# Attention products on tiles of TensorE's array: scores on 64 rows, value products in 32 columns

**Profiler page.** How to read it: one execution, slowest core, us unless ns; L and a number is a source line. 1 busy time by engine, 2 the same in 40 slices (tenths; PEclk the granted TensorE clock), 3 DMA queues, 4 the chain that set the end, 5 groups by cost and what they waited for, 6 DMA issues and landing times. The chain is left out here.

```text
span 3048.9 us, 36820 instructions
## 1 busy us (share of the span) xinstructions
PE 2478.2 (81%) x11672; PEld 971.7 (32%) x11672; DVE 2517.7 (83%) x3218; ACT 1440.5 (47%) x2428; POOL 2024.0 (66%) x1533
## 2 busy tenths in 40 slices
PE   5778878787878787777777788776998988989898
PEld 1222222121212221222212122113963547952632
DVE  4999999999999999999999998896755556832546
ACT  4444444454535444444444345333555534555465
POOL 6999999999999999989899888884200001200100
PEclk7999999999999999999999988888999989989999
DMA  4223132323231322233132221311000014200000
GB/s 136 79 76 91 56 96 61 91 61 91 61 91 62 86 76 76 86 102 96 56 94 59 80 79 51 89 56 63 1 0 1 1 55 118 61 4 0 1 0 11
DMA packets 89915, 187.29 MB, mean 61 GB/s; under 512 B 13009, under 2 KB 42577, under 8 KB 89105
## 3 DMA queue, kind: packets, MB, share of 16 engines
q1 hardware_dynamic: 89744, 185.23, 21.1%
HBM read 152.75 MB, written 32.42 MB: 61 GB/s over the span
## 5 line engine op out<-in xcount | busy, mean ns | idle before, releaser
L531 POOL TENSOR_TENSOR ssm_weighed<-ssm_state,ssm_c_rep 128x750 f32<-128x750 f32 (+2 forms) x960 | 1359.7, 1432 | 141.2 <-DVE ssm_state L473 119.6
L426 ACT ACTIVATE work<-work,a_neg 128x750 f32<-128x750 f32 (+2 forms) x960 | 784.2, 818 | 1008.3 <-PE work L269 1000.4
L269 PE MATMUL work<-ssm_stack,selector 96*128 96x512 bf16 (+3 forms) x2986 | 777.9, 344 | 447.9 <-DVE ssm_state L473 415.0
L473 DVE TENSOR_TENSOR_SCAN ssm_state<-work,ssm_dbx 128x750 f32<-128x750 f32 (+2 forms) x1022 | 1013.7, 1048 | 4.3 <-ACT work L426 3.9
L319 PE MATMUL ysum<-ssm_weighed,ssm_weights 128*64 128x375 f32 (+1 forms) x3584 | 840.1, 549 | 0.7 <-POOL ssm_weighed L531 0.7
L455 DVE TENSOR_TENSOR ssm_dbx<-work,ssm_b_rep 128x750 f32<-128x750 f32 (+2 forms) x640 | 552.8, 864 | 76.5 <-PE work L269 75.2
L269 PEld LDWEIGHTS work<-ssm_stack,selector 96*128 96x128 bf16 x2986 | 186.8, 98 | 1299.2 <-DVE ssm_state L473 837.9
L473 DVE TENSOR_TENSOR_SCAN ssm_state<-work,ssm_pool_dbx 128x187 f32<-128x187 f32 (+2 forms) x514 | 523.1, 1049 | 5.4 <-ACT work L426 5.4
L521 POOL TENSOR_TENSOR ssm_pool_dbx<-ssm_rows_in,ssm_b_rep 128x750 f32<-128x750 f32 (+2 forms) x320 | 458.5, 1433 | 14.1 <-DMA ssm_rows_in<-dx_rows 14.1
L319 PEld LDWEIGHTS ysum<-ssm_weighed,ssm_weights 128*64 128x64 f32 x3584 | 187.8, 143 | 300.1 <-issue 276.5
L799 POOL MEMSET atL3v<- 128x384 f32 x4 | 1.5, 421 | 135.8 <-POOLq L673 135.8
(11 more groups left out here) (435 smaller groups left out, 2730.7 us busy)
## 6 DMA issues: line engine op xcount, KB each, us to landing
ssm_rows_in<-dx_rows SPq DMA_DIRECT2D x512, 187.5 KB, 3.4
split<-ssm_part SPq DMA_DIRECT2D x60, 281.2 KB, 4.1
ssm_stack<-split SPq DMA_DIRECT2D x30, 562.5 KB, 6.8
ssm_rows_in<-dx_rows SPq DMA_DIRECT2D x44, 187.0 KB, 3.3
ssm_rows_in<-dx_rows SPq DMA_DIRECT2D x84, 93.5 KB, 2.7
skewL<-atL2pad SPq DMA_DIRECT2D x16, 282.0 KB, 3.1
dx_rows<-ssm_val SPq DMA_DIRECT2D x12, 375.0 KB, 3.8
atL2sh<-skewL SPq DMA_DIRECT2D x16, 280.5 KB, 3.1
```

Source lines behind the costliest of these rows:

```text
L269: mm = pe.matmul(work[:, start + a:start + b], selector[:, 128 * (k % 16):128 * (k % 16) + 128], stack[gr.i % 2][k // 16][:, 2 * h + t, a: ...
L426: act.activation(work[:, at:at + gr.width], work[:, at:at + gr.width], ACT.Exp, scale=a_neg[:, PAIRS * gr.layer + k:PAIRS * gr.layer + k + ...
L473: op = dve.tensor_tensor_scan(state[u % RING][:, a:a + gr.L], work[:, at + a:at + a + gr.L], source[:, a:a + gr.L], 0.0, ALU.mult, ALU.add)
L531: pool.tensor_tensor(weighed[u % PAST][:, 0:gr.width], state[u % RING][:, 0:gr.width], repeated(c_rep, gr, h), ALU.mult).then_inc(weighed_ ...
```

**Starting point.**

- median of 3 runs: 3055.35 us (3042.61 to 3058.89)
- profiled execution: 3050.73 us, its span 3048.9 us
- mean granted clock of TensorE in it: 0.934
- TensorE matmul busy: 2478.2 us (81%)
- TensorE weight load busy: 971.7 us (32%)
- VectorE busy: 2517.7 us (83%)
- ScalarE busy: 1440.5 us (47%)
- GpSimd busy: 2024.0 us (66%)
- DMA: 187.29 MB, mean 61 GB/s

**Task.**

```python
# L0: four heads of 16, output projection
qkv = jnp.einsum('bnc,oc->bno', x, W_qkv) + b_qkv
attn = jnp.einsum('bhnd,bhmd->bhnm', q, k) * SCALE
attn = jax.nn.softmax(attn, axis=-1)
out = jnp.einsum('bhnm,bhmd->bhnd', attn, v)
return jnp.einsum('bnc,oc->bno', out.transpose(0, 2, 1, 3).reshape(B, N, C), W_proj) + b_proj
# L1 and L3: the same with one head of 64 and no output projection
# L2: four heads, projection, and scores by position
content_score = jnp.einsum('bshd,bthd->bhst', q + u_bias, k)
pos_score = rel_shift(jnp.einsum('bshd,thd->bhst', q + v_bias, p))
score = (content_score + pos_score) / np.sqrt(D)
...
h = h + _L0_attn_ref(_layernorm(h, axis=-1), ...)
h = h + _L0_ffn_ref(_layernorm(h, axis=-1), ...)
# and so for L1, L2, L3
```

**Modification.** With `H` heads there are now `H` masks instead of two per head, and scores multiply the 64 rows of one half of the batch at a time, the halves alternating. Each (half, head) pair's value product writes `TILE` = 32 (L0, L2) or 64 (L1, L3) output partitions of its own, from as many columns of values; the two groups of heads lie behind each other in the output bank. The output projection becomes two accumulated products with rearranged weights. The position scores are tiled as the scores. In L1 and L3 the value projection shares the bank of queries and keys, with the waits that this takes. The weights of the attentions L2 and L3 move to a load of their own, which arrives during the phases before and is waited for in the norm ahead of L2.

```diff
-    def norm(self, src, dst, again=None, closing=None):
+    def norm(self, src, dst, again=None, closing=None, loaded=None):
...
+                if loaded:
+                    @block.sync
+                    def _(sp):
+                        sp.wait_ge(loaded, 16)
...
+        nb = 2
+        NE = NV // nb
+        TILE = 128 // NV
+        ROWS = D
         NI = 2 * G
         NH = NV * G
...
-            qz = [sb(f"q{p}", [128, NH, TOK]) for p in range(2)]
+            qz = [sb(f"q{p}", [128, H, TOK]) for p in range(2)]
             qs = [sb(f"qs{p}", [128, TOK]) for p in range(2)]
             ks = [sb(f"k{p}", [128, TOK]) for p in range(2)]
-            vz = [[sb(f"v{p}{t}", [128, NH * (128 + dh)]) for t in range(2)] for p in range(2)]
+            vz = [[sb(f"v{p}{t}", [128, NH, TILE]) for t in range(2)] for p in range(2)]
...
-            o_s = [sb(f"o{p}", [128, TOK]) for p in range(2)]
-            mask = sb("mask", [128, NH])
+            o_s = [sb(f"o{p}", [128, G, TOK]) for p in range(2)]
+            mask = sb("mask", [128, H])
             rscale = sb("rscale", [128, 1])
             bias = sb("bias", [128, 2])
-            nb = NV // 2
             S = [ps(f"S{p}", [128, nb, PIECE]) for p in range(2)]
             T = ps("T", [128, 2, PIECE])
-            O = ps("O", [128, PIECE])
+            O_bank = ps("O", [128, PIECE])
+            O = O_bank[:, 0:G * TOK].rearrange("p (g n) -> p g n", g=G)
             M = ps("M", [128, PIECE])
-            V = M if a["proj"] else ps("V", [128, PIECE])
+            V = M
             set_up, prepared, pos_proj = sem("set_up"), sem("prepared"), sem("pos_proj")
...
             def s_view(m, n):
-                return S[m % 2][0:n, :, 0:2 * TOK]
+                return S[m % 2][0:n, :, 0:NE * TOK]
+
+            def half(h):
+                return slice(ROWS * h, ROWS * h + ROWS)
...
-                                    for v in range(NV):
-                                        mm = pe.matmul(S[m % 2][0:n, v // 2, (v % 2) * TOK:(v % 2) * TOK + TOK],
-                                                       q_pos[p][:, QO[t]:QO[t] + n], pos_heads[:, g * NV + v, :],
-                                                       start=True, stop=True)
+                                    for e in range(NE):
+                                        for h in range(nb):
+                                            mm = pe.matmul(S[m % 2][0:n, h, e * TOK:e * TOK + TOK],
+                                                           q_pos[p][half(h), QO[t]:QO[t] + n], pos_heads[half(h), NE * g + e, :],
+                                                           start=True, stop=True)
                                     mm.then_inc(pos_scored, 1)
...
-                masked_here = NH // 2
+                masked_here = (H + 1) // 2
...
-                        if at.batch(4):
+                        if H > 1 and at.batch(4):
                             b, p = at.batch(4)
                             here = settle(pool, b + 1)
                             pool.wait_ge(self.ready[0], self.ready[1])
                             pool.wait_ge(qk_copied, here)
-                            for v in range(masked_here, NH):
+                            for v in range(masked_here, H):
                                 op = pool.tensor_scalar(qz[p][:, v, :], qs[p][:, :], mask[:, v:v + 1], None, ALU.mult)
                             op.then_inc(masked_pool, 1)
...
                             pe.wait_ge(x_copied, b + 1)
+                            pe.wait_ge(v_placed, SLACK + b if a["proj"] else SLACK + b - 1)
                             if a["proj"]:
-
-                                pe.wait_ge(v_placed, SLACK + b)
                                 pe.wait_ge(added_in, SLACK + b - 2)
-                            elif not (isinstance(b, int) and b == 0):
-                                pe.wait_ge(qk_copied, b)
                             pe.matmul(M[:, 0:TOK], self.w(L + "wq"), xb[p][:, :], start=True, stop=True)
...
-                            for v in range(NV):
-                                mm = pe.matmul(S[x % 2][0:n, v // 2, (v % 2) * TOK:(v % 2) * TOK + TOK],
-                                               qz[p][:, g * NV + v, QO[t]:QO[t] + n], ks[p][:, :], start=True, stop=True)
+                            for e in range(NE):
+                                for h in range(nb):
+                                    mm = pe.matmul(S[x % 2][0:n, h, e * TOK:e * TOK + TOK], qz[p][half(h), NE * g + e, QO[t]:QO[t] + n],
+                                                   ks[p][half(h), :], start=True, stop=True)
                             mm.then_inc(scored, 1)
...
-                            pe.wait_ge(qk_copied, b + 1)
+                            pe.wait_ge(qk_copied, b + 1 if a["proj"] else min(b + 2, 8) if at.i is None else b + 2)
...
-                            pe.matmul(M[:, 0:TOK], self.w(L + "wo"), o_s[p][:, :], start=True, stop=True).then_inc(projected, 1)
+                            for g in range(G):
+                                mm = pe.matmul(M[:, 0:TOK], self.w(L + "wo", 128 * g, 128), o_s[p][:, g, :], start=g == 0, stop=g == G - 1)
+                            mm.then_inc(projected, 1)
...
-                            for v in range(NV):
-                                gv = g * NV + v
-                                for k in range(2):
-                                    mm = pe.matmul(O[:, QO[t]:QO[t] + n], vz[p][k][0:QN[k], gv * 128:gv * 128 + 128],
-                                                   probT[x % 2][k][0:QN[k], v, 0:n], start=(gv == 0 and k == 0),
-                                                   stop=(gv == NH - 1 and k == 1))
+                            for k in range(2):
+                                for v in range(NV):
+                                    head = v // NE * H + NE * g + v % NE
+                                    mm = pe.matmul(O[TILE * v:TILE * v + TILE, g, QO[t]:QO[t] + n], vz[p][k][0:QN[k], head, :],
+                                                   probT[x % 2][k][0:QN[k], v, 0:n], start=k == 0, stop=k == 1)
                             mm.then_inc(valued, 1)
...
-                            dve.tensor_tensor(hidden[:, cols], O[:, 0:TOK], hidden[:, cols], ALU.add).then_inc(o_copied, 1)
+                            dve.tensor_tensor(hidden[:, cols], O[:, 0, :], hidden[:, cols], ALU.add).then_inc(o_copied, 1)
...
-                                out = vz[p][t][0:QN[t], :].rearrange("p (v c) -> p v c", c=128 + dh)[:, :, 0:dh]
+                                out = vz[p][t][0:QN[t], :, 0:dh]
...
-                            act.activation(o_s[p][:, :], O[:, 0:TOK], ACT.Copy).then_inc(o_copied, 1)
+                            act.activation(o_s[p][:, :, :], O, ACT.Copy).then_inc(o_copied, 1)
...
-            P.norm(hidden, xn, ("a2_gamma", "a2_beta") if L == "L2" else None)
+            P.norm(hidden, xn, ("a2_gamma", "a2_beta") if L == "L2" else None, None, late_loaded["attention"] if L == "L2" else None)
...
         H = ATTN[L]["heads"]
+        dh = 64 // H
         for v in range(2 * H):
-            dh = 64 // H
-            at(L + "mask")[v * dh:(v + 1) * dh, v] = scale[L]
-    diag("L0wo", g["L0_attn_W_proj"].T); col("L0bo", g["L0_attn_b_proj"])
-    diag("L2wo", g["L2_attn_Wout"]); col("L2bo", g["L2_attn_bout"])
+            at(L + "mask")[v * dh:(v + 1) * dh, v % H] = scale[L]
+    for L, wo in (("L0", g["L0_attn_W_proj"].T), ("L2", g["L2_attn_Wout"])):
+        for k in range(2):
+            for v in range(4):
+                head, to = 2 * k + v % 2, 128 * k + 64 * (v // 2)
+                at(L + "wo")[32 * v:32 * v + 16, to:to + 64] = wo[16 * head:16 * head + 16]
```

More of the change, by code:

```diff
@@ L229, in _ @@
                         sp.wait_ge(y_taken, HALF)
-                        a, b = PC.loads[j // 8 - 1]
+                        a, b = PC.loads["first" if j == 8 else "L0"]
                         sp.dma_start(x[0][:, a:b], post_w[:, a:b]).then_inc(early_loaded, 16)
@@ L603, in post_columns, with attention @@
         c.add(n, 1)
-    for L, a in ATTN.items():
+    for L, f in FFN.items():
+        c.add(L + "wr", 2 * f["E"])
+        c.add(L + "br", 2 * f["E"])
+    c.add("L1scale", 1)
+    c.add("L2b2s", 1)
+    def attention(L):
+        a = ATTN[L]
         for n in ("wq", "wk", "wv", "bv"):
@@ L608, in post_columns @@
             c.add(L + n, 1)
-        c.add(L + "mask", 2 * a["heads"])
+        c.add(L + "mask", a["heads"])
         if a["proj"]:
-            c.add(L + "wo", 128)
+            c.add(L + "wo", 256)
             c.add(L + "bo", 1)
@@ L617, in post_columns, with experts @@
             c.add(L + "v", 1)
[L618 to L625, removed]
+    def experts(L):
+        f, start = FFN[L], c.n
+        nb = f["E"] * f["blocks"] + f["shared"]
         c.add(L + "w1", nb * 128)
@@ L629, in post_columns @@
         c.add(L + "b2", 128)
-        c.loads.append((start, c.n))
+        c.loads[L] = (start, c.n)
```

(43 more changed lines are left out.)

**After the run.** Run time went down by 1.6%.

The changed kernel takes 3004.03 us (median of 4 runs, 2998.76 to 3006.85) where the kernel before, now with 4 runs, takes 3052.77: 48.7 us less, ratio 0.9836, 95% interval [0.9811, 0.9861]. Its profiled execution has a span of 3005.1 us. The forecast was 3005, and the sum came out; its terms did not all do so.

The account below looks back on a forecast made before the run. The prediction took TensorE to bound the first attention, with VectorE next. Gains of 23 (first attention), 14 (third), 8 (one-head attentions) and 6 us (position stage), about 51 off 3049, gave 3005 us, range 2985 to 3030.

Parts of the forecast that it names:

- TensorE is the limit of the first attention, then VectorE takes over: First attention: TensorE falls from 4.01 to about 2.85 us an item, VectorE then sets about 3.2, saving 23 us.
- Scores 0.10 us a pass: Attention scores: a pass of 187 columns, 0.16 us before, costs 0.10 when overlapped, so an item's scores lose 0.45 us.
- Four column tiles overlap little better than two: Value products: both passes of a product use the same tile, so an item's products fall only from 1.75 to about 0.95 us.
- The third attention gains 14 us: Third attention: an item falls from 4.3 us to 3.85, VectorE's 3.55 plus waits, saving 14 us.
- The attentions of one head gain 8 us: Second and fourth attentions: 2.4 us an item falls to about 2.15, held back by keys and values sharing a bank; 8 us together.
- The position stage gains 6 us: Position stage: bound by scores, but its stores already hold the DMA engines 0.58 of 62 us, so only 6 us gained.
- Nothing else moves: Outside the attention loops and position stage: scans stay as they are; set-ups and ends have a forecast gain of 0.

**Why the prediction was right.**

The main cause of the measured gain is that TensorE no longer sets the pace of the attentions. With four tiles of 32 columns side by side, an item's value products take 0.45 us instead of 1.75, and with two tiles of 64 rows its scores 0.80 instead of 1.27. In the first attention TensorE had been busy in every microsecond of a stretch of 80; its loop (from the first to the last maximum on VectorE) fell from 121.8 to 102.0 us. Either part alone made the kernel 31.6 to 31.7 us faster, both together 48.7 (3052.77 to 3004.03 us). The predicted 3005 was met, but misses of opposite sign helped.

- **TensorE is the limit of the first attention, then VectorE takes over: right.** The forecast was a gain of 23 us there; the traces show 19.8, and 22.6 in a second trace of the same attention code (a kernel that only clears more memory ahead of the loops). The forecast's 23 is 0.75 us times 31 items, where its own 4.01 and 3.2 us an item are 0.81 apart; the loop before took 3.93 an item. That VectorE is the next limit is shown by moving its masks to GpSimd, and with them its wait for the keys: the loop, 102.0 and 99.2 us in those two traces, went to 96.9 and the kernel to 2983.36. It is also the likeliest reason why the parts do not add up: 31.6 and 31.7 us would make 63.

- **Scores 0.10 us a pass: right.** 8 passes take 0.80 us at the full clock.

- **Four column tiles overlap little better than two: wrong.** The forecast took 0.95 us for 16 passes, arguing that both passes of a product use the same tile. Measured are 0.45 us, 0.028 a pass, where a pass of 128 columns took 0.11. The value products in 80 us of the first attention before and in 65 us after (costliest groups: busy, mean ns of one pass):

```profile
L1070 PE MATMUL atL0O<-atL0pt,atL0v 96*128 96x96 f32 (+3 forms) x319 | 38.6, 274 | 0.0
...
L1097 PE MATMUL atL0O<-atL0pt,atL0v 96*32 96x91 f32 (+3 forms) x304 | 11.4, 274 | 1.3 <-ACT atL0o L1179 1.3
```

  304 passes of 274 ns within 11.4 us of busy time: by the profile, which models where a matmul ends, seven passes are in flight on average, where before it was two (319 passes of 274 ns in 38.6 us). That different tiles load weights and multiply in parallel is what the Trainium skill states (TensorEngine Tiling (Array Packing), Key Properties); the trace agrees, with 0.45 us for 16 passes. In the forecast's own sum the error changes nothing, since VectorE's 3.2 us an item stood above TensorE's 2.85; no run tests this.

- **The third attention gains 14 us: over-sized.** It gained 6.2 (132.8 to 126.6; 7.0 in the second trace). The step took TensorE's durations at full clock for granted. Freed of work, TensorE idles, and the granted clock changes between its two levels, 2.4 GHz (1.00) and 1.2 GHz (0.50). Four stretches of this loop, in two pairs (window, us, busy PE, PEld, DVE, ACT, POOL with counts, granted clock, DMA share, GB/s):

```profile
2592.00:2598.00 6.00, 2.64 (x38) 2.10 (x39) 4.94 (x9) 3.95 (x16) 1.83 (x3) 1.00 0.26 73
2598.00:2604.00 6.00, 6.00 (x53) 4.63 (x55) 5.82 (x11) 3.68 (x15) 0.00 (x0) 0.56 0.30 72
...
2610.00:2616.00 6.00, 3.23 (x48) 2.44 (x50) 5.43 (x9) 3.48 (x13) 1.84 (x3) 0.99 0.17 45
2616.00:2622.00 6.00, 6.00 (x56) 4.49 (x54) 5.81 (x12) 4.15 (x17) 0.00 (x0) 0.50 0.36 96
```

  TensorE is busy 2.64 of 6 us at full clock, then 6.00 of 6 at 0.56; again 3.23, then 6.00 at 0.50. Idle first, it then works at the lower level and is late. The Trainium skill (TensorE: Matmul & The Clock Gate, What's actually happening) says that the clock gate follows how busy the array has been, and the rows agree. Over the loop the clock went from 1.00 to 0.77. That a lower clock costs time is shown by the attentions of one head in four kernels in which their code is the same (the changed one, one with more clears ahead of the loops, and two with the value products of the four-head attentions issued twice and three times): their eight loops took 33.7 to 33.9 us at a clock of 0.94 and 34.9 to 35.2 at 0.88 or 0.89. For the third attention two runs speak for it: with only the value products in tiles this loop took 135.1 us, 2.3 more than before, with VectorE's work unchanged and a clock of 0.85; and with every value product of the four-head attentions issued a second time, the clock rose to 0.88 there and to 0.94 in the first attention, the loops fell to 123.5 and 97.3 us, and the kernel took 2985.52 us, 18.5 less than the changed one for more work. So the higher clock gave back 2 to 3 us in the loop of the third attention and 2 to 5 in the first, against the two traces of the changed attentions. It is not shown to explain all of the shortfall: tripled products, at a clock of 0.90, left the third at 126.1 us, though TensorE had more work there (busy for 105.42 us, with doubled products for 97.02). That the doubled products act through the clock alone is the likeliest reading, but they also shift when buffers come free, and this was not taken apart.

- **The attentions of one head gain 8 us: over-sized.** They gained 3.1 (36.0 and 36.0 to 35.2 and 33.7). Not TensorE but VectorE's order was the limit that stayed: it stops at the start of every batch step to wait for the keys, as long as before. The waits of the second attention, before and after:

```profile
DVE atL1q L1084 <- ACT atL1k L1148: 8.3, 7, 1.6
```

```profile
DVE atL1q L1110 <- ACT atL1k L1174: 8.3, 7, 1.7
```

  With the mask made by GpSimd, VectorE has no such wait, and the loops take 31.3 and 31.2 us. The prediction kept this wait in its terms for four heads and left it out here, giving as the brake the bank that keys and values share. The bank alone was not varied, but in 35 us of the second attention TensorE's weight load for the value projection waits for the copy of the keys only once, for 0.5 us. A lower clock took its share too: 35.2 us at 0.88 in the second attention, 33.7 at 0.94 in the fourth, which has the same code.

- **The position stage gains 6 us: right in kind.** From the first copy of position scores to the third attention's first maximum it gained 7.8, and its limit moved to the stores as expected. The scores did this: with them alone in tiles it took 48.0 us, with value products alone 55.8, before 56.3. The waits of the changed kernel (engine, line, what it waited for, us, times, longest):

```profile
ACT atL2pad L931 <- DMA skewL<-atL2pad: 21.4, 13, 2.6
DVE atL2pad L899 <- DMA skewL<-atL2pad: 15.6, 11, 2.2
```

  Before, the same two copies had waited 2.3 and 1.8 us for the stores, and some 64 us in all for the scores.

- **Nothing else moves: wrong, by +19 and -7 us.** The set-ups ahead of the loops, from GpSimd's first clear on, lost 12.0 us. Value tiles of 256 columns in place of 1152 are cleared by GpSimd in 1.1 us, not 4.3, and in a trace with more clears added the set-ups of the two four-head attentions were 2.3 and 1.9 us longer. With the value products alone in tiles the four set-ups lost 5.3 us, with the scores on 64 rows and their fewer masks alone 6.6. The ends of the attentions, from the last maximum to the next norm, lost another 7.1 us, 5.6 of them in the third. There ScalarE and VectorE stand still until the last 32 passes of value products are done. These passes before and after, both at a clock of 0.50:

```profile
2690.13 6.97 PE L1070 MATMUL atL2O<-atL2pt,atL2v 96*128 96x91 f32 x32
```

```profile
2651.74 1.44 PE L1097 MATMUL atL2O<-atL2pt,atL2v 96*32 96x91 f32 x32
```

  Against these, the rest took 7.3 us more, 6.3 of them in norms: the four ahead of the attentions, from their first matmul to the next block, 45.4 us instead of 42.1, and the last one, to the kernel's end, 16.4 instead of 13.4, with first matmuls of 830 ns (median) where it was 478. Whether the change or chance decided at which clock they ran was not taken apart. Clears of the value tiles (before, after):

```profile
L799 POOL MEMSET atL2v<- x4: 1058/1121/1158, 2482.4 to 2485.5; 128x1152 f32 x4
```

```profile
L825 POOL MEMSET atL2v<- x4: 306/308/336, 2463.3 to 2464.1; 128x256 f32 x4
```

In sum, the loops and the position stage were forecast at 51 us and gave 36.9; set-ups and ends gave 19.1 that no term had; the rest took back 7.3. That makes 48.7. So it was partly luck that the number was met: the mechanism, relief of TensorE down to VectorE's pace, was right; the sizes of the column tiles, of the third attention and of the attentions of one head were not, and neither was the nothing for all else.

**What to carry to other kernels.**

When TensorE is relieved until another engine sets the pace, do not cost its remaining work at the clock of the trace before: look at the granted clock of the stretch after, and at what stands around it. Price the one-off work ahead of a loop too, as tiles that shrink fourfold also shrink their clears, and follow each engine's order for waits that stay (here VectorE's wait for the keys, 8.3 us in 36 before and after). The next gain lies in that order: masks on the idle GpSimd made 2983.36 us of 3004.03.

**What was not expected of the hardware.**

Four float32 products in tiles of 32 columns run side by side: 16 passes, each some 0.27 us long, take 0.45 us, though two passes of one product share a tile. And repeating work can shorten a kernel: 448 more passes in each of two loops raised the granted clock from 0.84 to 0.94 and from 0.77 to 0.88, and the kernel ran in 2985.52 instead of 3004.03 us. A change between tilings may not be free: ahead of most groups of scores and transposes no weight load runs for 0.2 to 0.5 us, with nothing in the profile to wait for, which before did not occur in 80 us of the first attention. In 65 us of the changed kernel (waits view: us in total, times, longest):

```profile
PEld atL0T L1064 <- issue: 3.9, 14, 0.5
PEld atL0S L1053 <- issue: 2.6, 11, 0.3
```

The Trainium skill states that changing the tiling mode drains TensorE (TensorEngine Tiling (Array Packing), Key Properties). The rows agree for the transposes, which use all rows of the array: with only the scores on 64 rows such gaps stay ahead of them (4.3 us in 17 times in 65 us), with only the value products in tiles there is none. But scores right behind value products in 32 columns often follow without a gap (as at 2174.13 us of the changed kernel), so the drain as the cause of all gaps is not shown.
